# A vision transformer layer on one core: the shifts of a head group in two portions, a shorter lead of the score maxima, and a rewritten feed-forward stage

## The edit

The 25 query chunks of a group are split into portions of 14 and 11 chunks, each with its own maxima, shifts, transpose and 8 transfers. The token stage takes the maxima of the first portion of the first group only (392 tiles); the attention stage takes 28 tiles ahead of its first step, and every step takes 4 tiles at a distance of 420. Tiles of a group are thus taken in its own first 70 steps, and those of the next one from step 70 on; the last group has 280 tiles of its own. The store loop of the attention stage is unrolled, and the identity matrix comes from the token stage. In the feed-forward stage the activation scale is folded into the inverse deviation, one clip moves ahead of the rounding, so that one pass and two copies per unit are gone; the sum of the bias (line 1399) waits for the quantised hidden values of its unit; the hidden activations have two buffers; the product is scaled in PSUM; and the loops over units are unrolled.

```diff
+BOUNDS = [0, 14, CHUNKS]
+PORTIONS = list(zip(BOUNDS, BOUNDS[1:]))
+STARTS = [lo * CHUNK // TILE for lo in BOUNDS[:-1]]
...
-    MAXES = CHUNKS * GROUP * TILES
+    MAXES = BOUNDS[1] * GROUP * TILES
...
     STEPS = TILES * CHUNKS
     PER_STEP = GROUP
     MAXES = STEPS * PER_STEP
-    LEAD = CHUNKS * PER_STEP
-
-
-    TURN = PER_STEP
-    assert (MAXES + 1) % SB == 2 and STEPS % PB == 1 and GROUPS == SB == PB
-    first_bank = [2 * ((g - 1) % GROUPS) % SB for g in range(GROUPS)]
+    ROUND = GROUP * TILES
+
+
+    FIRST = BOUNDS[1] * ROUND
+    LEAD = FIRST + ROUND
+
+
+    turns = sorted([(hi * ROUND - LEAD + MAXES * (hi * ROUND <= LEAD) + PER_STEP, int(hi * ROUND <= LEAD), p)
+                    for p, (_, hi) in enumerate(PORTIONS)])
+    assert [e for _, e, _ in turns] == [0] * (len(PORTIONS) - 1) + [1]
+    PLACES = MAXES + len(turns)
...
+        def tile(b, g, i):
+
+            t = LEAD + i
+            return (g, t) if t < MAXES else ((g + 1) % GROUPS, t - MAXES)
...
+            def shift_load(n, g, p):
+                hold(sp, passed, rows_done, index(n, p) + 1)
+                lo, hi = PORTIONS[p]
...
+                            sp.dma_start(A[g][row:row + 1, r, 1, lo * CHUNK:hi * CHUNK].rearrange("o (c t) -> o c t", t=CHUNK),
+                                         shift_rows[at:at + hi - lo, s, :]).then_inc(shift_in, 16)
...
-                with sp.Fori(0, TILES - 1) as it:
+                for it in range(TILES):
+
+                    for at, later, p in turns:
+                        if it * CHUNKS <= at // PER_STEP < (it + 1) * CHUNKS and (left or not later):
+                            shift_load(n + later, (g + later) % GROUPS, p)
                     store(b, g, n, it)
-                if left:
-                    shift_load(n + 1, (g + 1) % GROUPS)
-                store(b, g, n, TILES - 1)
...
-                for t in range(TURN, LEAD):
-                    score_max(1, 0, t)
+                for f in range(LEAD - FIRST):
+                    if f == PER_STEP:
+                        pe.wait_ge(s_read, PER_STEP - SB + 1)
+                        turn(PER_STEP % SB, 0)
+                    x = f + int(f >= PER_STEP)
+                    if x - SB == PER_STEP:
+                        pe.wait_ge(rows_done, 1)
+                    elif x >= SB:
+                        pe.wait_ge(s_read, x - SB + 1 - int(x - SB > PER_STEP))
+                    tile_score(0, FIRST + f, x % SB)
 
             def body(b, g, n, left):
-                ng, nng = (g + 1) % GROUPS, (g + 2) % GROUPS
-                pe.wait_ge(shift_in, n * 128 + 128)
+                ng = (g + 1) % GROUPS
                 hold(pe, passed, v_in[g], b * 32 + 32)
                 before = None
                 for it in range(TILES):
+                    if it in STARTS:
+                        pe.wait_ge(shift_in, index(n, STARTS.index(it)) * 128 + 128)
                     for k in range(CHUNKS):
                         step = it * CHUNKS + k
-                        last = it == TILES - 1
-                        if not last:
-                            mg, q = ng, n
-                            tiles = range(LEAD + PER_STEP * step, LEAD + PER_STEP * (step + 1)) if left else range(0)
-                        else:
-                            mg, q = nng, n + 1
-                            tiles = range(PER_STEP * k, PER_STEP * (k + 1)) if left == 2 else range(0)
+                        mine = range(PER_STEP * step, PER_STEP * (step + 1))
+                        limit = MAXES if left else MAXES - LEAD
+                        tiles = [i for i in mine if i < limit]
                         ready = n * (PAIRS * STEPS) + (PAIRS * step + 1)
-                        if last and left == 2 and k == 0:
-                            pe.wait_ge(qk_in[nng], (after(b, g) + int(nng == 2)) * QK_LOADS)
-                            if nng == 2:
+                        if tiles and tiles[0] == MAXES - LEAD:
+                            pe.wait_ge(qk_in[ng], (b + int(ng != 1)) * QK_LOADS + (0 if ng == 2 else 16))
+                            if ng == 2:
                                 pe.wait_ge(bias_in, BIAS_LOADS + BIAS_KEY_LOADS)
-                        if last and left and k == TURN // PER_STEP:
-                            turn(nng, n + 1, left == 1)
-                        for t in tiles[0:2]:
-                            score_max(mg, q, t)
-
-                        sides = (1, 0) if len(tiles) and of_round[tiles[0] % ROUND][2] else (0, 1)
+                        for at, later, p in turns:
+                            if at == mine[0] and (left or not later):
+                                x = at + len([y for y, *_ in turns if y < at])
+                                if at <= limit:
+                                    wait_bank(n, x)
+                                turn(bank(g, x), index(n + later, p))
...
+            def shifts(g, n, p):
+
+                k, count = index(n, p), GROUP * (PORTIONS[p][1] - PORTIONS[p][0])
+                if not isinstance(k, int) or k:
+                    dve.wait_ge(s_read, n * MAXES + (PORTIONS[p][1] * ROUND - FIRST))
+                    nc.vector.reduce_max(row_max[p][:].rearrange("p e r c -> p (e r c)"), tile_max[p][:].rearrange("p e r c m -> p (e r c) m"),
                                          axis=AX.X).then_inc(max_done, 1)
-
...
+                    dve.wait_ge(max_done, k + 1)
...
             def first():
-                shifts(0, 0)
-                tiles(1, 0, range(TURN))
-                turned_rows(1, 0)
-                tiles(1, 0, range(TURN, LEAD))
+                dve.wait_ge(shift_cleared, 1)
+                shifts(0, 0, 0)
+                for f in range(LEAD - FIRST):
+                    if f == PER_STEP:
+                        turned_rows(PER_STEP % SB, 0, 0)
+                    read((f + int(f >= PER_STEP)) % SB, FIRST + f, f + 1)
 
             def body(b, g, n, left):
-                ng, nng = (g + 1) % GROUPS, (g + 2) % GROUPS
-                if left:
-                    tiles(ng, n, range(LEAD, MAXES))
-                    shifts(ng, n + 1)
-                    if left == 2:
-                        tiles(nng, n + 1, range(TURN))
-                    turned_rows(nng, n + 1)
-                if left == 2:
-                    tiles(nng, n + 1, range(TURN, LEAD))
+                done, limit = 0, MAXES if left else MAXES - LEAD
+                for at, later, p in turns:
+                    if left or not later:
+                        x = at + len([y for y, *_ in turns if y < at])
+                        tiles(b, g, n, range(done, min(at - PER_STEP, limit)))
+                        shifts((g + later) % GROUPS, n + later, p)
+                        tiles(b, g, n, range(min(at - PER_STEP, limit), min(at, limit)))
+                        turned_rows(bank(g, x), n + later, p)
+                        done = at
+                tiles(b, g, n, range(done, limit))
 
...
+                dve.wait_ge(rstd_steps, 5)
+                dve.wait_ge(ready, 8)
+                nc.vector.tensor_scalar(rstd[:], rstd[:], inv_a[0:SUB, 0:1], None, ALU.mult).then_inc(rstd_steps, 1)
...
-            def normal(u, p):
-
-                if from_unit(u, 2):
-                    dve.wait_ge(S["y_done"], SUBS * (u - 1))
-                nc.vector.tensor_copy(stat[:, p, :, 0], mean[:, bass.ds(u, 1), :].rearrange("q u s -> q (u s)")).then_inc(S["stat_done"], 1)
-                nc.vector.tensor_copy(stat[:, p, :, 1], rstd[:, bass.ds(u, 1), :].rearrange("q u s -> q (u s)")).then_inc(S["stat_done"], 1)
-                dve.wait_ge(S["stat_done"], 2 * u + 2)
+            def normal(u):
                 at_least(dve, S["y_rounded"], u)
                 for s in range(SUBS):
-                    nc.vector.tensor_scalar(y[:, s, :], h2[:, bass.ds(u, 1), s, :].rearrange("q u d -> q (u d)"), stat[:, p, s, 0:1],
-                                            stat[:, p, s, 1:2], ALU.subtract, ALU.mult).then_inc(S["y_done"], 1)
-
-            def quantised(u, p):
+                    nc.vector.tensor_scalar(y[:, s, :], h2[:, u, s, :], moments[:, u, s, 0:1], rstd[:, u, s:s + 1],
+                                            ALU.subtract, ALU.mult).then_inc(S["y_done"], 1)
+
+            def quantised(u):
 
                 dve.wait_ge(S["y_done"], SUBS * u + SUBS)
-                at_least(dve, S["y_low"], u)
-                nc.vector.tensor_scalar(yq[:], y[:], inv_a[0:SUB, 0:1], MAGIC, ALU.mult, ALU.add).then_inc(S["y_rounded"], 1)
+                at_least(dve, S["xq_done"], u)
+                nc.vector.tensor_scalar(yq[:], y[:], QN, MAGIC, ALU.max, ALU.add).then_inc(S["y_rounded"], 1)
                 dve.wait_ge(S["y_rounded"], u + 1)
-                at_least(dve, S["xq_done"], u)
-                nc.vector.tensor_scalar(yc[:], yq[:], MAGIC, QP, ALU.subtract, ALU.min).then_inc(S["y_low"], 1)
-                dve.wait_ge(S["y_low"], u + 1)
```

(158 more changed lines are left out.)

75 lines of the change are left out of this document (27 added, 48 removed).

## The program it belongs to

```python
h = tok_ref(x, W, b)                         # patches @ W + b + positional embedding
h = h + attn_ref(layernorm(h), ...)
h = h + ffn_ref(layernorm(h), ...)

# attn_ref, per image and head
scores = q @ k.T / sqrt(16) + chebyshev_bias(alphas, 3136)
ctx = softmax(scores, axis=-1) @ v

# ffn_ref
a = alpha_a1.mean()
xq = round(clip(x0 / a, -8, 7))
wq1 = round(clip(w1 / alpha_w1[:, None], -8, 7))
x1 = (xq @ wq1.T) * alpha_w1 * a + b1
x1 = clip(gelu(x1), -10, 10)
hq = round(clip(x1 / alpha_a2.mean(), -8, 7))
x2 = (hq @ wq2.T) * alpha_w2 * alpha_a2.mean() + b2     # wq2 like wq1
```

## The kernel as it stood

| | before |
|---|---|
| median time | 5687.66 us |
| profiled execution, its own time | 5686.71 us |
| its span | 5684.9 us |
| TensorE matmul busy | 5347.6 us (94%) |
| VectorE busy | 5039.7 us (89%) |
| ScalarE busy | 4038.5 us (71%) |
| maxima of the token stage on VectorE (line 506) | 700 tiles, 391.4 us |
| their matmuls on TensorE (line 376) | 700, 262.9 us |
| maxima of the attention stage on VectorE (line 915) | 7700 tiles, 4124.8 us |
| exponentials on ScalarE (line 889) | 4200, 3623.6 us |
| issue of one transfer of shifts (line 749) | 0.66 us, 96 of them |
| feed-forward net: from one unit's normalising passes (line 1311) to the next's, 5533.03 to 5542.36 us | 9.33 us |
| the copies of the transposed values on ScalarE (line 1366) | 28, 25.3 us |

### One profiled run, no edit

One profiled execution on the slowest core, in us unless ns is written; L12 is line 12 of the kernel. 1 busy time (PEld: TensorE's weight loads), 2 busy tenths in 40 slices (PEclk: granted clock), 3 DMA queues, 4 the chain that ended last, 5 costly groups with the idle time before them and its releaser, 6 DMA issues. The chain is left out here.

```text
span 5684.9 us, 130731 instructions
## 1 busy us (share of the span) xinstructions
PE 5347.6 (94%) x44912; PEld 2235.9 (39%) x44912; DVE 5039.7 (89%) x9694; ACT 4038.5 (71%) x4877; POOL 201.0 (4%) x152
## 2 busy tenths in 40 slices
PE   8788899999999999999999999999999999999566
PEld 5333334444444344444443444444433333211344
DVE  4899999999999999999999999999999999400588
ACT  3211168788787787887877878878878778899277
POOL 2111000000000000000000000000000000000311
PEclk8899889999999999999999999999999999999777
DMA  5444330110300300303003003021030000000701
GB/s 156 117 120 108 85 41 5 23 29 7 47 5 7 46 7 6 46 7 45 7 5 47 7 5 47 5 33 21 5 47 5 7 6 5 7 6 6 219 27 41
DMA packets 195179, 207.56 MB, mean 37 GB/s; under 512 B 57472, under 2 KB 172931, under 8 KB 194495
## 3 DMA queue, kind: packets, MB, share of 16 engines
q1 hardware_dynamic: 190978, 189.73, 15.8%
q10 hardware_dynamic: 3584, 9.64, 0.6%
HBM read 119.45 MB, written 79.23 MB: 35 GB/s over the span
## 5 line engine op out<-in xcount | busy, mean ns | idle before, releaser
L889 ACT ACTIVATE P<-st_ps 128x896 f32<-128x896 f32 x4200 | 3623.6, 914 | 910.8 <-PE st_ps L795 907.4
L915 DVE TENSOR_REDUCE tile_max<-s_ps 128x1 f32<-128x512 f32 (+1 forms) x7700 | 4124.8, 614 | 74.4 <-PE s_ps L790 72.4
L795 PE MATMUL st_ps<-A,B 64*128 64x448 bf16 x16800 | 2116.9, 350 | 17.9 <-issue 2.5
L804 PE MATMUL o_ps<-P,V 128*17 128x448 f32 x16800 | 1989.5, 546 | 4.4 <-ACT P L889 4.4
L790 PE MATMUL s_ps<-B,A 63*128 63x512 bf16 (+1 forms) x7700 | 1653.2, 359 | 36.3 <-DVE tile_max L915 24.8
L795 PEld LDWEIGHTS st_ps<-A,B 64*128 64x128 bf16 x16800 | 1081.4, 94 | 481.4 <-ACT P L889 284.8
L790 PEld LDWEIGHTS s_ps<-B,A 63*128 63x128 bf16 x7700 | 548.0, 93 | 1676.0 <-DVE tile_max L915 1469.5
L804 PEld LDWEIGHTS o_ps<-P,V 128*17 128x17 f32 x16800 | 278.1, 95 | 669.9 <-issue 653.3
L506 DVE TENSOR_REDUCE tile_max<-s_ps 128x1 f32<-128x448 f32 x700 | 391.4, 617 | 29.6 <-PE s_ps L376 27.9
L1149 DVE RECIPROCAL rec<-c_ps 112x48 f32<-112x48 f32 x28 | 12.5, 446 | 406.9 <-PE c_ps L1092 405.9
L376 PE MATMUL s_ps<-B,Z 128*128 128x448 bf16 x700 | 262.9, 395 | 77.1 <-DVE tile_max L506 74.8
(11 more groups left out here) (123 smaller groups left out, 1652.1 us busy)
## 6 DMA issues: line engine op xcount, KB each, us to landing
qk_scratch<-parts SPq DMA_DIRECT2D x84, 336.0 KB, 2.2
B<-qk_scratch SPq DMA_DIRECT2D x288, 98.0 KB, 7.8
A<-qk_scratch SPq DMA_DIRECT2D x288, 98.0 KB, 7.0
ctx_scratch<-ctx_sb SPq DMA_DIRECT2D x84, 224.0 KB, 2.0
cx<-ctx_scratch SPq DMA_DIRECT2D x28, 672.0 KB, 5.0
v_scratch<-v_sb SPq DMA_DIRECT2D x28, 357.0 KB, 4.0
V<-v_scratch SPq DMA_DIRECT2D x12, 816.0 KB, 13.1
pe_sb<-in_pe SPq DMA_DIRECT2D x28, 336.0 KB, 4.8
```

The costliest lines, as they stand in the source:

```text
L795: return nc.tensor.matmul(st_ps[:, r, e, 0:TILE], B[g][at, r, s, k * CHUNK:(k + 1) * CHUNK], A[g][at, r, s, it * TILE:(it + 1) * TILE], st ...
L804: mm = nc.tensor.matmul(o_ps[32 * h:32 * h + VW, 0:TILE], V[g][:, k, h, :], P[:, (g + step) % PB, h // 2, h % 2, :], start=(k == 0), stop= ...
L889: nc.scalar.activation(P[:, (g + step) % PB, r, :, :], st_ps[:, r, :, 0:TILE], ACT.Exp).then_inc(p_done, 1)
L915: nc.vector.reduce_max(tile_max[:, e, r, k, m:m + 1], s_ps[:, bank(g, place(t)), 0:width], axis=AX.X).then_inc(s_read, 1)
```

## Timing with the edit

Run time went down by 3.3%.

The changed kernel takes 5501.4 us (median of 4 executions, 5497.11 to 5505.27) against 5687.06 us before: a ratio of 0.9673, 95% interval 0.9656 to 0.969. It is 3.3% faster. The forecast was 5541 us, with a range of 5495 to 5595 us. One of the four executions of a later experiment, the one with matmuls done twice, was in a slower state (6036.09 us at a mean granted clock of 0.836, the others at 0.978 to 0.980) and is left out of its comparison.

What follows compares the result with a forecast made beforehand. VectorE was taken as the limit in the token stage, attention steps with maxima and feed-forward net. Token stage -120, attention net +9 (-30, +27, +12) and feed-forward -36 sum to -147 us: 5541 us, range 5495 to 5595 us.

Steps and rivals of the forecast that it cites:

- the two that were kept small out of caution: Token stage, -120 us, 70% of the 172 us of removed reductions; feed-forward net, -36 us.
- the discount: Token stage: TensorE, at 83% before, becomes the next limit, so only 70% of 172 us is gained, -120 us.
- Ahead of the first step: Start of attention: 72 fewer tiles at 0.53 us are -38 us, of which -30 us is kept.
- The caution: Start of attention: -30 kept of -38 us, since the first shifts' transfers must land behind only 28 tiles.
- The price in the attention stage: Attention steps: +27 us for 95 steps that get maxima, +12 us for second chains of shifts.
- a second chain of shifts per group: Attention stage: each group's added chain costs about +1 us, +12 us in all.
- the limit of the steps with maxima: Attention steps with maxima: VectorE is the limit, busy 393 of 400 us.
- The danger named: Attention: shifts miss their 13 us and TensorE stops 11 times, over 10 us each; held unlikely, slower 0.03.
- The 5705 us given for that case: Whole kernel: time if shifts miss their 13 us, TensorE stops 11 times and the token stage gains almost nothing.
- The mechanism: Feed-forward net: VectorE falls under ScalarE as copies go, a pass narrows and the bias sum stops slowing normalising passes; -36 us.
- as harmful as thought: Feed-forward net: the GpSimd bias sum (1.81 us) slows normalising passes, 0.71 us each; placed later, it should not.

## Review

### Why the prediction was right, and where its terms were off

The forecast was 5541 us, 147 us less than before, and 5501.4 us were measured, 186 us less: inside the range, near its lower end. Of the terms, the two that were kept small out of caution, the token stage and the feed-forward net, account for nearly all of the difference.

**The main cause is the number of reductions that VectorE does in the token stage.** There it was the limit, busy 57.5 of 60 us. With the change 308 of 700 reductions of 0.56 us left the stage, 172 us of work, and the stage became 145.2 us shorter, of 182.0 us in all. That this is VectorE's load and not TensorE's was shown from both sides: with 308 of the remaining 392 reductions done twice the stage was 146.8 us longer, as long as before the change; with 308 of the matmuls done twice it was 0.9 us longer, and 8.4 us longer than in the shortest trace of the same token stage.

**The step that failed in the token stage was the discount.** The forecast took 70% of the 172 us, -120 us, because TensorE, at 83% busy, was to become the next limit. The stage gained 84% of it. TensorE was not near: it absorbed 308 more matmuls, as it had idle time and its granted clock, 0.91 to 0.97 in windows from 180 to 480 us, was 1.00 in the same windows when it was fuller. Its busy share overstated how full it was, for two reasons that the traces show: the share was read at a granted clock below 1.00, and the records of matmuls overlap (0.35 us long, 0.19 us apart). What was lost of the 172 us is new idle time of VectorE: in the whole stage it was idle 142.6 us, against 117.4 us before. Of these 25 us, 16 lie ahead of its reductions, where it waited for TensorE's scores (43.7 us ahead of 392 reductions, 27.9 us ahead of 700); the causes of the other 9 were not followed up.

**Ahead of the first step** -30 us were forecast and -26.7 us measured. The caution was right in kind: of the 72 tiles fewer (38 us), a part was lost because TensorE, once the 28 tiles were done, waited 12.1 us for the transfers of the first shifts before it began the first step. The view of the tile of shift rows after the change shows it, once, and the timeline shows what the queue did before:

```profile
L781 SPq DMA_DIRECT2D A<-shift_rows x192: 724/752/1476, 553.8 to 4954.3; - x192
...
  PE s_ps L820: 12.1, 1
```

```profile
543.41 10.23 SPq L144 DMA_DIRECT2D V<-v_scratch  x1
```

The queue had loads of the third group's bias and key rows and of the second group's values in front of these transfers. One load of values held it for 10.23 us, so the first transfer of shifts was issued at 553.8 us although its rows were copied at 537.1 us. Before the change the same load took 10.74 us there, hidden under 100 tiles of maxima. To issue the shifts ahead of these loads was not tried.

**The price in the attention stage came out as forecast, in part by luck.** +27 us were forecast for 95 steps that now carry maxima, and +12 us for a second chain of shifts per group, +39 in all; the steps became 39.0 us longer. The chain's share can be read apart: from one row maximum to the same one ten or eleven groups on, a group takes (4897.5 - 1060.7) / 10 = 383.7 us before and 384.7 us after, +1.0 us per group. But the forecast's 1 us per chain came from no measurement, and with portions of 18 and 7 chunks, which have just as many chains, a group took 383.9 us, only 0.2 us more than before. So what the 1.0 us pays for is open. The forecast also took VectorE as the limit of the steps with maxima; in the kernel before TensorE was busy 398 of 400 us there and VectorE 393, and no run tells the two apart. The price does not hang on it, as it was taken from the lengths of steps. The danger named, that shifts have only 6 steps (13 us) to arrive and TensorE stops for them eleven times, did not come about: apart from the 12.1 us at the start there is no such wait. The 5705 us given for that case do not follow from its own terms: with the whole gain of the token stage lost the sum is 5661 us, and eleven stops of 4 us, not of over 10, lead from there to 5705 us.

**In the feed-forward net** -36 us were forecast and -47.6 us measured. The mechanism was right: VectorE, which had set the pace, fell below ScalarE. The size was off because the forecast left about 10 us of the 46 us between 28 units of 9.33 us (261 us) and ScalarE's own work (215 us) unclaimed, without a reason given. Nearly nothing of that was needed: ScalarE's 107.6 + 82.2 + 25.8 = 215.6 us of work fill 218.8 us of net. The sum on GpSimd was as harmful as thought: with its old place restored the normalising passes went from 387 back to 718 ns and the net from 218.8 to 240.8 us. Beside the two passes that read the product from PSUM it slows nothing; they took 951 and 958 ns before, with GpSimd idle, and take 958 and 957 ns after, with the sum beside them. The timelines of one unit, first with the sum in its old place, then in its new one:

```profile
5352.15 2.75 DVE L1356 TENSOR_SCALAR y<-h,moments,rstd 112x192 f32<-112x192 f32 x4
5352.31 1.88 POOL L1442 TENSOR_TENSOR h2b<-h,b2r 112x768 f32<-112x768 f32 x1 [6.44 <-DVE o L1378]
```

```profile
5355.09 1.83 POOL L1443 TENSOR_TENSOR h2b<-h,b2r 112x768 f32<-112x768 f32 x1 [5.46 <-DVE hq L1392]
5355.85 0.96 DVE L1378 TENSOR_TENSOR o<-y_ps,h2b 112x768 f32<-112x768 f32 x1
5356.73 1.24 DVE L1356 TENSOR_SCALAR y<-h,moments,rstd 112x192 f32<-112x192 f32 x4
```

The Trainium skill, in "SBUF — State Buffer", section "Who interferes with whom", says that a VectorE instruction in a two-port mode and a GpSimd instruction block each other for a whole instruction, and that one with at most one SBUF input outside those modes does not contend. This case's traces agree as far as they show it: beside the sum one of a unit's four passes stretched from 0.37 to 1.9 us, the length of the sum, and the passes that read PSUM did not stretch. In which mode a pass ran no trace shows.

With the old feed-forward stage and the new token and attention stages the kernel took 5547.0 us against 5501.4 us, and its net was 266.8 us long, as before the change: the gain of the feed-forward stage does not depend on the other stages, and the differences can be added.

### What to carry to other kernels

Work that can be done in several stages costs what the limiting engine of each stage asks for it: a tile of maxima cost 0.47 to 0.52 us in the token stage, where VectorE was the limit, and 0.07 us (0.29 us per step of four) in the last group, whose steps had left VectorE without work. When one engine is relieved, check whether the next one's busy share was measured at a reduced granted clock, and whether its records overlap, before discounting the gain by it. In this kernel the sum on GpSimd cost nothing beside the VectorE passes that read PSUM, and 22 us beside those that go from SBUF to SBUF.

### What was not expected of the hardware

In the token stage 308 more matmuls on TensorE cost 0.9 to 8.4 us of some 530, while the granted clock, 0.91 to 0.97 in the windows from 180 to 480 us, became 1.00. The opposite pair is the kernel before and the kernel after with 308 reductions done twice. VectorE has 700 reductions in both, and the stage is 679.5 and 681.1 us long. The second has 308 matmuls fewer; TensorE is busy 44 to 47 of 60 us instead of 49 to 50, and the granted clock is 0.74 to 0.83 instead of 0.88 to 0.91. In both pairs the clock is lower where TensorE has less to do, and the length of the stage, which VectorE sets, hardly changes with it. In the attention steps of the kernel after, TensorE is busy over 96% of the time, and the granted clock is 0.96 in the first 58 us and 0.99 to 1.00 from 620 us on.
